# Output projection and some of the queries from high and low parts, wq and wo split on chip, queries projected ahead of keys

### What is the reference?

```python
# B, T, HID = 2, 512, 512; H, KV, HD = 32, 8, 128; FF = 512; all float32
mod = (silu(c) @ wmod).reshape(B, 6, 1, HID)          # sa, ca, ga, sb, cb, gb
ga, gb = (sign(g) * max(abs(g), 0.25) for g in (ga, gb))
h = layernorm(x) * (1 + ca) + sa
q, k, v = h @ wq, h @ wk, h @ wv                      # 32 query heads, 8 key and value heads
q, k = rope(q), rope(k)
att = softmax(causal(q @ k.T / sqrt(HD)))
x = x + ga * ((att @ v) @ wo)
h = layernorm(x) * (1 + cb) + sb
x1, x2 = split(h @ w12.T + b12)
x = x + gb * ((silu(x1) * x2) @ w3.T + b3)
```

### What does the change do?

Every wo block is cut into a high part (ScalarE, ring of two) and a low part (GpSimd, in place over the raw block; the last one on VectorE), the attention result likewise, and the output projection is made of three fp32r products for each fp32 product. The queries of groups 2, 3 and 4 are made in the same way; their wq blocks are cut by ScalarE and VectorE in the iterations of groups 0 to 2. The rings of raw blocks have four places. In the loop the queries of the next group are projected right after the first two scores, ahead of the keys; the scaling of the probabilities moves from VectorE to ScalarE, the add of the rotated queries from VectorE to GpSimd. In group 0 the add and the low part of the keys move from VectorE to GpSimd.

```diff
-WQ_RING, WO_RING = 6, 6
+WQ_RING, WO_RING = 4, 4
+SPLIT_Q = range(2, 5)
...
-        wo_s = sb("wo", [P, WO_RING, REP // 2, HID])
-        wq_s = sb("wq", [P, WQ_RING, KC // 2, GD])
+        wo_s = [sb("wo_hi", [P, 2, REP // 2, HID], f32r)]
+        wo_raw = over("wo_raw", [P, WO_RING, REP // 2, HID])
+        wo_s.append(sb("wo_lo", [P, WO_RING, REP // 2, HID], f32r))
+        wq_hi_s = sb("wq_hi", [P, 2, KC // 2, GD], f32r)
+        wq_s = over("wq", [P, WQ_RING, KC // 2, GD])
+        wq_lo_s = sb("wq_lo", [P, WQ_RING, KC // 2, GD], f32r)
...
             for g in range(KV):
+                if g >= 1:
+                    load_wo(2 * g + 1)
                 if 1 <= g < KV - 2:
                     load_wk(g + 2)
-                if 2 <= g <= len(LATE):
-                    load_wmod(g - 1)
                 for w in (2 * g + 6, 2 * g + 7):
                     if w < 2 * KV:
                         load_wq(w)
-                if 1 <= g < KV - 2:
-                    load_wo(2 * g + 1)
...
+                if 1 <= g < KV - 1:
+                    load_wo(2 * g + 2)
...
+                    w = 2 * g + u
+                    if g in SPLIT_Q:
+                        pe.wait_ge(wq_lo, w - 2 * SPLIT_Q.start + 1)
+                    else:
+                        pe.wait_ge(*wq_done(w))
                     for k in range(2 * u, 2 * u + 2):
-                        last = pe.matmul(q_bank[:, :], h_own[:, k, :], wq_s[:, (2 * g + u) % WQ_RING, k % 2, :],
-                                         start=(k == 0), stop=(k == KC - 1))
+                        if g in SPLIT_Q:
+                            for n, (a, b) in enumerate(PARTS):
+                                part = (wq_hi_s[:, w % 2, k % 2, :], wq_lo_s[:, w % WQ_RING, k % 2, :])[b]
+                                last = pe.matmul(q_bank[:, :], hT[a][:, k, 0:T:SPLIT], part, start=(k == 0 and n == 0),
+                                                 stop=(k == KC - 1 and n == len(PARTS) - 1))
+                        else:
+                            last = pe.matmul(q_bank[:, :], h_own[:, k, :], wq_s[:, w % WQ_RING, k % 2, :],
+                                             start=(k == 0), stop=(k == KC - 1))
...
-                pe.wait_ge(*wo_done(w))
-                for h in (2 * half, 2 * half + 1):
-                    last = pe.matmul(out_bank[:, :], attn[:, g % 2, h, :], wo_s[:, w % WO_RING, h % 2, :],
-                                     start=(g == 0 and h == 0), stop=(g == KV - 2 and h == REP - 1))
+                pe.wait_ge(wo_lo, w + 1)
+                for a in range(2):
+                    if a == 1:
+                        pe.wait_ge(attn_low_made, g + 1)
+                    for h in (2 * half, 2 * half + 1):
+                        for b in range(2 - a):
+                            last = pe.matmul(out_bank[:, :], attn[a][:, h, :], wo_s[b][:, w % (2, WO_RING)[b], h % 2, :],
+                                             start=(w == 0 and h == 0 and a == 0 and b == 0),
+                                             stop=(g == KV - 2 and h == REP - 1 and a == 1))
                 last.then_inc(wo_made, 1)
...
-                first_q(k)
+                if k < KC - 1:
+                    first_q(k)
                 first_k(k)
+                if k == KC - 1:
+                    first_q(k)
                 if k < KC - 1:
...
+            project_k(1, (0, 1))
             turn_q(0)
-            project_k(1)
+            project_k(1, (2, 3))
             for g in range(KV - 1):
                 scores(g, 0)
                 scores(g, 1)
+                project_q(g + 1)
                 if g == 0:
-                    project_q(1)
-                else:
+                    turn_p(g, 0)
+                scores(g, 2)
+                if g == 0:
+                    turn_p(g, 1)
+                scores(g, 3)
+                if g >= 1:
                     project_k(g + 1)
                     attend(g - 1)
-                turn_p(g, 0)
-                scores(g, 2)
-                if g >= 1:
-                    project_q(g + 1)
-                turn_p(g, 1)
-                scores(g, 3)
+                    turn_p(g, 0)
+                    turn_q(g + 1)
+                    turn_p(g, 1)
                 if g < NT:
                     project_v(g)
                 else:
                     project_out(g - 1, 0)
-                turn_q(g + 1)
+                if g == 0:
+                    turn_q(g + 1)
                 turn_p(g, 2)
                 if 1 <= g < NT:
                     project_out(g - 1, 0)
...
-                for h in range(REP):
-                    last = pe.matmul(last_banks[n][:, cols], attn[:, (KV - 1) % 2, h, :],
-                                     wo_s[:, (2 * KV - 2 + h // 2) % WO_RING, h % 2, cols],
-                                     start=(h == 0), stop=(h == REP - 1))
+                for a in range(2):
+                    if n == 0 and a == 1:
+                        pe.wait_ge(attn_low_made, KV)
+                    for h in range(REP):
+                        w = 2 * KV - 2 + h // 2
+                        for b in range(2 - a):
+                            last = pe.matmul(last_banks[n][:, cols], attn[a][:, h, :], wo_s[b][:, w % (2, WO_RING)[b], h % 2, cols],
+                                             start=(a == 0 and b == 0 and h == 0), stop=(a == 1 and h == REP - 1))
...
-                link(nc.vector.tensor_tensor(heads(q_sin)[:, :, 1, :], heads(q_bank)[:, :, 0, :], table(sin_q_sb, 1),
-                                             ALU.mult))
-                nc.vector.tensor_tensor(q_cos[:, :], q_cos[:, :], q_sin[:, :], ALU.add).then_inc(q_sum, 1)
+                nc.vector.tensor_tensor(heads(q_sin)[:, :, 1, :], heads(q_bank)[:, :, 0, :], table(sin_q_sb, 1),
+                                        ALU.mult).then_inc(q_roped, 1)
...
+            def wq_low(w):
+                dve.wait_ge(wq_hi, w - 2 * SPLIT_Q.start + 1)
+                low(wq_lo_s[:, w % WQ_RING, :, :], wq_s[:, w % WQ_RING, :, :], wq_hi_s[:, w % 2, :, :], wq_lo)
...
-            def normalise(g, r):
+
+            def invert(g, r):
                 t, n = tile_at(r), NT * g + r
                 dve.wait_ge(exped, n + 1)
-                link(nc.vector.reciprocal(row_inv[:, t:t + 1], row_sum[:, t:t + 1]))
-                nc.vector.tensor_scalar(probs[t][:, :], probs[t][:, :], row_inv[:, t:t + 1], None, ALU.mult).then_inc(normed, 1)
+                nc.vector.reciprocal(row_inv[:, t:t + 1], row_sum[:, t:t + 1]).then_inc(inverted, 1)
+
+            def attn_low(g):
+                dve.wait_ge(attn_made, g + 1)
+                if g > 0:
+                    dve.wait_ge(wo_made, 2 * g)
+                by_head = "p h (t w) -> p h t w"
+                low(attn[1][:, :, :].rearrange(by_head, t=NT), o_bank[:, :].rearrange("p (t h w) -> p h t w", t=NT, h=REP),
+                    attn[0][:, :, :].rearrange(by_head, t=NT), attn_low_made)
             def p_low(g, r):
                 t, n = tile_at(r), NT * g + r
...
+            rotate_k(0)
             rotate_q(0)
-            rotate_k(0)
-            dve.wait_ge(k_roped, 1)
-            nc.vector.tensor_tensor(k_cos[:, :], k_cos[:, :], k_sin[:, :], ALU.add).then_inc(k_sum, 1)
-            q_low(0)
             v_low(0)
             v_low(1)
-            dve.wait_ge(k_hi, 1)
-            low(kT[1][:, 0, :], k_cos[:, :], kT[0][:, 0, :], k_lo)
+            q_low(0)
             v_low(2)
             v_low(3)
             for g in range(KV - 1):
                 maximum(g, 0)
                 maximum(g, 1)
-                normalise(g, 0)
-                normalise(g, 1)
-                rotate_k(g + 1)
+                if g == 0:
+                    rotate_k(g + 1)
+                invert(g, 0)
+                invert(g, 1)
+                rotate_q(g + 1)
                 maximum(g, 2)
-                p_low(g, 0)
-                normalise(g, 2)
-                rotate_q(g + 1)
+                if g == 0:
+                    p_low(g, 0)
+                    invert(g, 2)
                 maximum(g, 3)
-                p_low(g, 1)
-                normalise(g, 3)
-                q_low(g + 1)
+                if g > 0:
+                    rotate_k(g + 1)
+                    invert(g, 2)
+                    invert(g, 3)
+                    attn_low(g - 1)
+                    p_low(g, 0)
+                    q_low(g + 1)
+                    p_low(g, 1)
+                else:
+                    p_low(g, 1)
+                    invert(g, 3)
+                    q_low(g + 1)
                 if g < NT:
                     v_low(NT + g)
+                if g + 2 in SPLIT_Q:
+                    wq_low(2 * g + 4)
+                    wq_low(2 * g + 5)
                 p_low(g, 2)
                 if V_HALF <= g < V_HALF + 2:
                     dve.wait_ge(mod_made, g - V_HALF + 1)
...
             def copy_attn(g):
                 act.wait_ge(attended, g + 1)
```

(161 more changed lines are left out.)

8 lines of the change are left out of this document (2 added, 6 removed).

### What did one profiled run look like?

One profiled execution on the slowest core, in us unless ns is written; L12 is line 12 of the kernel. 1 busy time (PEld: TensorE's weight loads), 2 busy tenths in 40 slices (PEclk: granted clock), 3 DMA queues, 4 the chain that ended last, 5 costly groups with the idle time before them and its releaser, 6 DMA issues.

```text
span 189.4 us, 2503 instructions; the slowest of 8 cores (188.1 to 189.6 us)
## 1 busy us (share of the span) xinstructions
PE 181.7 (96%) x816; PEld 127.7 (67%) x816; DVE 119.9 (63%) x311; ACT 88.0 (46%) x196; POOL 59.0 (31%) x48
## 2 busy tenths in 40 slices
PE   6999999979989999999999999999999999999993
PEld 3379678655768667775867585586577477787572
DVE  1561651898987565763856585987798585528113
ACT  2365846166463355534554636465535255242510
POOL 1023521602822143237326522852592210000000
PEclk9999999999999999999999999999999999999999
DMA  4999973089999500069709951999999100000001
GB/s 135 333 366 247 345 211 111 2 228 322 301 332 347 192 0 0 3 197 253 269 2 267 278 178 47 268 314 305 341 347 328 48 3 0 3 0 0 0 3 55
DMA packets 8947, 33.08 MB, mean 175 GB/s; under 512 B 995, under 2 KB 1251, under 8 KB 8038
## 3 DMA queue, kind: packets, MB, share of 16 engines
q1 hardware_dynamic: 8934, 32.91, 55.1%
HBM read 32.65 MB, written 0.26 MB: 174 GB/s over the span
## 4 chain that ended last, share of the span: by engine, by line
PE 86%; DVE 9%; issue 2%; ACT 1%
PE out_bank L460 13%; PE q_bank L400 11%; PE kv_bank L377 9%; PE o_bank L450 8%; PE s_bank L427 7%; PE kv_bank L301 6%; PE kv_bank L390 4%; PE t_bank L438 4%; PE s_bank L596 3%; PE s_bank L360 2%; PE t_bank L317 2%; PE q_bank L346 2%; PE q_bank L408 1%; PE t_bank L301 1%; DVE v_lo L623 1%
## 5 line engine op out<-in xcount | busy, mean ns | idle before, releaser
L460 PE MATMUL out_bank<-wo,attn 128*128 128x512 f32 x56 | 26.1, 597 | 0.0
L875 ACT ACTIVATE pT_hi<-t_bank 128x512 fp32r<-128x512 f32 (+3 forms) x32 | 13.7, 436 | 25.8 <-PE t_bank L438 25.8
L400 PE MATMUL q_bank<-wq,h_own 128*128 128x512 f32 x56 | 25.2, 592 | 0.0
L917 ACT ACTIVATE probs<-probs,neg_max 128x512 f32<-128x512 f32 (+3 forms) x32 | 17.8, 558 | 14.4 <-DVE neg_max L707 14.4
L623 DVE TENSOR_TENSOR pT_lo<-t_bank,pT_hi 128x512 fp32r<-128x512 f32 (+3 forms) x32 | 15.4, 486 | 9.4 <-ACT pT_hi L875 9.1
L1059 POOL TENSOR_TENSOR kT_lo<-k_cos,kT_hi 128x512 fp32r<-128x512 f32 x7 | 12.1, 1732 | 24.4 <-ACT kT_hi L875 24.4
L1044 POOL TENSOR_TENSOR wv_lo<-wv_raw,wv_hi 128x512 fp32r<-128x512 f32 x8 | 10.5, 1326 | 26.5 <-ACT wv_hi L875 26.5
L400 PEld LDWEIGHTS q_bank<-wq,h_own 128*128 128x128 f32 x56 | 10.2, 190 | 10.1 <-issue 10.1
L1055 POOL TENSOR_TENSOR k_cos<-k_cos,k_sin 128x512 f32<-128x512 f32 x7 | 9.0, 1290 | 24.1 <-DVE k_sin L664 24.1
L707 DVE CUSTOM_DVE_ANT_0 probs<-s_bank,mask_sb 128x512 f32<-128x512 f32 (+3 forms) x30 | 14.2, 494 | 3.1 <-PE s_bank L427 2.7
L460 PEld LDWEIGHTS out_bank<-wo,attn 128*128 128x128 f32 x56 | 9.9, 190 | 9.1 <-issue 9.1
(11 more groups left out here) (223 smaller groups left out, 411.5 us busy)
## 6 DMA issues: line engine op xcount, KB each, us to landing
wq<-wq_dram SPq DMA_DIRECT2D x16, 512.0 KB, 10.0
wo<-wo_dram SPq DMA_DIRECT2D x16, 512.0 KB, 11.7
wmod_sb<-wmod_late_dram SPq DMA_DIRECT2D x4, 1024.0 KB, 6.3
wmod_sc_sb<-wmod_sc_dram SPq DMA_DIRECT2D x4, 512.0 KB, 10.2
wv_raw<-wv_dram SPq DMA_DIRECT2D x4, 512.0 KB, 6.6
wk_raw<-wk_dram SPq DMA_DIRECT2D x8, 256.0 KB, 11.7
w_first<-w_dram SPq DMA_DIRECT2D x1, 1024.0 KB, 14.3
wv_raw<-w_dram SPq DMA_DIRECT2D x1, 1024.0 KB, 18.8
```

The source lines that it names most:

```text
L400: last = pe.matmul(q_bank[:, :], h_own[:, k, :], wq_s[:, (2 * g + u) % WQ_RING, k % 2, :], start=(k == 0), stop=(k == KC - 1))
L460: last = pe.matmul(out_bank[:, :], attn[:, g % 2, h, :], wo_s[:, w % WO_RING, h % 2, :], start=(g == 0 and h == 0), stop=(g == KV - 2 and ...
L875: nc.scalar.activation(dst, src, ACT.Copy).then_inc(done, 1)
L917: nc.scalar.activation(probs[t][:, :], probs[t][:, :], ACT.Exp, bias=neg_max[:, t:t + 1], scale=-1.0, accum_out=row_sum[:, t:t + 1]).then_ ...
```

### What were the times without the change?

| | before |
|---|---|
| time, median of 3 runs | 192.68 us (191.82 to 192.78) |
| profiled execution, its own time | 191.4 us |
| its span, by the page | 189.4 us (the 8 cores: 188.1 to 189.6) |
| TensorE products busy | 181.7 us, 96%, 816 instructions |
| TensorE weight loads busy | 127.7 us, 67% |
| VectorE busy | 119.9 us, 63%, 311 instructions |
| ScalarE busy | 88.0 us, 46%, 196 instructions |
| GpSimd busy | 59.0 us, 31%, 48 instructions |
| DMA | 33.08 MB, mean 175 GB/s |
| share of the chain that ended last | TensorE 86%, VectorE 9%, issue 2%, ScalarE 1% |

### What was predicted before the run?

TensorE's product lengths were taken to bound the kernel from about 54 us on, VectorE before. From 192.68 us, 7.8 saved on TensorE and 1 before 54 us, plus 2.5 of new waits, gave 186.4 us, range 183.8 to 190.0.

### Faster or slower?

The kernel now needs 2.7% less time.

The changed kernel takes 187.29 us (median of 4 runs, 186.61 to 188.06) against 192.57 us for the kernel before on the same chip (4 runs, 191.82 to 192.78): ratio 0.9727, 95% interval 0.9691 to 0.9762, faster by 5.3 us. The forecast was 186.4 us in a range of 183.8 to 190.0.

A forecast was written before the change was run, and what follows sets the result against it.

The forecast's parts named there:

- seven output blocks: Output projection on TensorE: seven blocks of four fp32 products become twelve fp32r products, 3.44 to 2.76 us each, saving 4.8 us.
- three query blocks: Queries of groups 2 to 4 on TensorE: three split blocks save 0.68 us each, 2.0 us in all.
- last output block: Two halves of 256 columns on TensorE: 1.92 us for the first, about 1.4 us once split, saving about 1.0 us together.
- work before the second group: Before 54 us VectorE limits, busy 23.99 of 26 us; taking adds and probability scaling off it gains an estimated 1 us.
- new waits: A charge of 2.5 us for waits on the parts made by the splits, where the order is tight.
- TensorE as the limit from 54 us on: From about 54 us to the end TensorE sets the time, so the length of its products counts; 7.8 us saved.
- the wq parts for group 2: First of two places where the order was called tight, at about 55 us; no separate size given.
- ScalarE's forecast of 15.7 us: ScalarE's work per group with wo and wq copies and the scaling: near 15.7 of about 16.3 us, said to fit.
- GpSimd's of 12.7: GpSimd's work per group: about 6.3 us plus 5.1 of wo and 1.3 of a query add, about 12.7, said to fit.
- the two places that the forecast named as tight: The wq parts for group 2, at about 55 us, and the low part of the keys before the next scores.
- The strongest way to the other side: ScalarE in groups 1 and 2 and GpSimd before scores delay TensorE 1.5 us in all seven groups, ending at 194.5 us; slower 0.05.
- the second place named as tight: The low part of the keys, projected later in each group and passing GpSimd twice before the next scores; no separate size.

### Why was the prediction right, and where it was off?

The forecast was 186.4 us, the time 187.29 us: the direction, the mechanism and the range held, and the gain was 5.3 us instead of 6.2. The main cause of the gain is the output projection: three fp32r products of 512 columns take TensorE less time than one fp32 product, and before the change TensorE had no gaps in groups 1 to 3. An output block fell from 3.44 to 2.75 us. With the output projection alone put back to fp32 the kernel took 190.64 us, ratio to the kernel before 0.9865 instead of 0.9727. With both splits put back, and only the new order and the moved work kept, it took 191.02 us (0.9896); with the queries alone put back, 187.55 us (0.9679).

Point by point, in us of the profiled spans (before 189.6 on the slowest core, after 184.6: 5.0 gained):

| term | forecast | measured |
|---|---|---|
| seven output blocks | 4.8 | 4.8 (7 x 0.68) |
| three query blocks | 2.0 | 1.65 if nothing waits (3 x 0.55); 0 or less in this kernel |
| last output block | 1.0 | 0.58 |
| work before the second group | 1 | 1.64 (1.37 before the first scores, 0.27 in group 0) |
| new waits | -2.5 | -3.7 |

The last line is what the groups took above their length without waits: 2.4 us in groups 1 to 3, 0.3 in group 6 and 1.1 in group 7. That the sum came within 1 us of the time is in part luck: the products saved 0.8 us less and the waits cost 1.2 us more than forecast, and the time before the second group gave 0.6 us of it back.

- TensorE as the limit from 54 us on: right where no new wait stood in its way. In groups 4 and 5, which had none, the gain is 0.68 and 0.71 us, the price difference of one block.
- The output blocks at 0.68 us: right to the hundredth.
- The last block was over-estimated, since like was not set against like. Its two halves took 1.92 and 1.73 us before and 1.63 and 1.44 after; in both kernels the first half is longer by 0.19 us. The forecast took the 1.92 for both halves before, and half the price of the 512-column products, 1.4, for both after. The two halves saved 0.58 us, not 1.0.
- The estimate for the time before 54 us was too low by 0.6 us. It named the relief of VectorE; with the new order and the moved work alone the start was 1.37 us shorter and group 0 0.27 us. The scaling of the probabilities, one of the two things named, begins only after the first scores, so it has no part in the 1.37 us. How much the adds gave and how much the order was not separated.
- The step that failed is the price of the query split together with its waits. The forecast counted 2.0 us for it and named the wq parts for group 2 as a tight place, but priced all new waits at 2.5 us and judged that the parts fit. A query block saves 0.55 us and not 0.68, and without waits groups 1 to 3 would have been 17.70 - 0.68 - 0.55 = 16.47 us long. Groups 1 to 3 took 18.18, 16.81 and 16.80, together 2.4 us over, and 1.7 of that in group 1 alone. There TensorE waits first for the low part of wq: from its first score product to its first split query product it took 2.06 us, against 1.33 us with both splits put back. Then it waits for the rotated queries, whose add stands on GpSimd behind two subtractions of wo of 2.4 us each: from the key products to the turning of the queries it took 5.88 us against 5.10. The same queue cost 0.3 us in each of groups 2 and 3 (5.41 us against 5.10). With the add moved ahead of the second subtraction group 1 took 17.39 us, and with only the queries put back to fp32 about 17.03 on six of the eight cores, with no gap on TensorE.
- The wq parts made the first of these waits and, together with the wo subtractions, the second. On ScalarE they stand ahead of the products of the late modulation, which the change had moved one group earlier, and on GpSimd the add of these stands ahead of the two wo subtractions. That add began 4.3 us after the first scores of group 1, and 2.4 us after them with the queries put back and the modulation's weights there in time; the add of the queries began 10.3 and 8.3 us after them. GpSimd stood idle for 4.2 us before the modulation add, and the high part of the first wo block was ready 2.7 us before its subtraction began. No run puts this subtraction ahead of the modulation add, so what that would give stays open.
- The length without waits was seen: on one core of the run with the queries' add moved, where VectorE's and GpSimd's work happened not to meet, groups 2 and 3 took 16.48 and 16.46 us.
- The query split cost time as built. With the queries put back to fp32 the three groups took 51.1 us on six cores and 51.53 on the slowest, where a transfer came late; with the split they took 51.79: its shorter products were wholly lost in waits, and the whole time did not differ measurably (ratio 0.9679, interval 0.9593 to 0.9765, against 0.9727).
- Load summed over a group was the wrong measure. ScalarE's forecast of 15.7 us of work per group was near the 16.02 measured in group 1 and above the 14.4 and 14.0 of groups 2 and 3. GpSimd's of 12.7, in which 6.3 us of earlier work would be 6.1 by the row it names, met the 12.4 of group 1 and fell short of the 14.3 and 15.2 of groups 2 and 3. VectorE's new subtractions, 1.21 us or more for each wq block, had no term. All fit into the group's length, and TensorE still waited, since what counts is when a given part is ready, not whether the engine finishes its sum.
- One wait was at neither of the two places that the forecast named as tight. At the end of group 7 VectorE made the last wo part, 2.12 us, ahead of two reads of 0.15 us each that TensorE's bias products need. With these reads moved ahead of it the stretch from group 7's first scores to the last output block fell from 13.54 to 12.77 us. This was the larger part of the 1.1 us that group 7 lost against its unhindered 12.45 us.
- The strongest way to the other side, 1.5 us of waits in all seven groups, did not come: groups 4 and 5 had none, group 6 0.3 us (14.57 against 14.97 - 0.68 = 14.29). That one is the second place named as tight: the low part of the keys was ready at 149.09 us, and the scores that close group 6 began at 149.19. The 194.5 us given for this case is 194.4 by the forecast's own terms.

### What carries over to other kernels?

Cutting an fp32 product into three fp32r products pays on a full TensorE (0.69 us against 0.86 us for each product of 512 columns here), but the parts must be made somewhere: count for each block when its low part is ready against when its product begins, not only the busy sum of the engines that make it. Small operations that TensorE waits for belong ahead of the long subtractions in an engine's order, but a move can shift other work into a collision: here it gained 0.8 us in one group and lost 0.6 us in the next two. A split whose parts arrive late can be dropped at no cost: without the queries' split the three groups were 0.7 us shorter. Compare all cores before explaining a difference on the slowest: a late transfer on one of them looked like the price of an order. Look also at what stands ahead of a long subtraction in its engine's order, and whether that is ready when the subtraction's own input is. Before moving an instruction on GpSimd, look at which VectorE instructions it will then run beside.

### What did the runs show of the hardware?

VectorE's subtraction of two SBUF operands and GpSimd's work get in each other's way, and the one that comes second waits. VectorE's 128x1024 subtraction took 1.21 us with GpSimd idle; started 0.83 us before the end of a GpSimd add, or together with a GpSimd subtraction of 1.30 us, such ones took 1.91 to 2.33 us. The other way round, GpSimd's 128x512 subtraction took 1.99 us when VectorE was ahead of it, against 1.29 us. The kernel before had it too: GpSimd's low part of the keys took 1.80 to 1.82 us in the six groups where VectorE's add of the queries had just begun, and 1.27 to 1.30 us once that add was on GpSimd. VectorE's subtractions with one operand in PSUM kept 0.69 us throughout (691 to 692 ns for all eight of the queries' low parts), with GpSimd 57% busy.

The Trainium skill, "SBUF — State Buffer", section "Who interferes with whom", states that a VectorE instruction with two SBUF inputs contends with a GpSimd instruction that reads SBUF, and that one with at most one SBUF input (outside the two-port modes) does not. This case's traces agree on both: 1.21 against 2.33 us for the first kind, 0.69 us always for the second. The same page of the Trainium skill, in "SBUF: two separate sides", says that the later of the two fully blocks. The durations agree to 0.15 us: with 0.83 us of overlap VectorE's subtraction took 1.91 us, where 0.83 + 1.21 is 2.04 us, and the last wo part of VectorE took 2.12 us when it began at 159.47 beside a GpSimd subtraction that ran from 158.12 to 160.50, where 1.03 + 1.21 is 2.24 us.

The weight loads of the split query products, whose stationary operand takes every fourth column, took 309 to 311 ns against 188 ns for dense fp32r ones. This may be why a query block saved 0.55 us and not the 0.68 us of an output block; no run here separates it.
